# Regrouping TensorE's order in the probability stage of a fused attention and mixture-of-experts layer

### What is the reference?

```python
xn = layernorm(x)
# attention
q, k, v = (xn @ Wq.T + bq), (xn @ Wk.T + bk), (xn @ Wv.T + bv)      # each to (16, 16 heads, 256, 8)
sim = einsum('bhid,bhjd->bhij', q, k) + bias * SCALE + causal
out = einsum('bhij,bhjd->bhid', softmax(sim), v)
attn = out.transpose(...).reshape(b, n, d) @ Wo.T + bo
# experts
logits = xn @ router_weight.T + router_bias
combine = softmax over the top 4 of 8, zero elsewhere
gate, up = split(einsum('nd,ejd->nej', xn, gate_up_proj) + gate_up_proj_bias)
act = (clip(up) + 1) * min(gate, 7) * sigmoid(1.702 * min(gate, 7))
ffn = einsum('ned,ne->nd', einsum('nei,edi->ned', act, down_proj) + down_proj_bias, combine)
return x + attn + ffn
```

### Which lines change?

Both key halves of a group's values are issued in one go, between the two pairs of scores of the group two places later. Everything else of TensorE (down products, router, projections, transposes, gate and up products) goes behind the second pair; groups 0 and 1, which have no values to multiply yet, keep a down product between their pairs. One down product moves from behind the last group's values into the loop. ScalarE's copy of a group's result moves between the two exponents.

```diff
-            def weigh_values(grp, kt):
+            def weigh_values(grp):
                 b, g = divmod(grp, 4)
-                if kt == 0:
-                    pr.fill(PV)
-                    pe.wait_ge(probs_ready, probs_n.step(2))
-                for r in range(4):
-                    h, p = 4 * r + g, probs[:, (4 * grp + r) % P_SLOTS, :]
-                    mm = nc.tensor.matmul(PV.ps[32 * r:32 * r + 32, kt * P:256], ...
-                if kt == 1:
-                    mm.then_inc(PV.full, 1)
-                    freed["heads", grp] = pr.released(PV)
+                pr.fill(PV)
+                pe.wait_ge(probs_ready, probs_n.step(2))
+                for kt in range(2):
+                    for r in range(4):
+                        h, p = 4 * r + g, probs[:, (4 * grp + r) % P_SLOTS, :]
+                        mm = nc.tensor.matmul(PV.ps[32 * r:32 * r + 32, kt * P:256], ...
+                mm.then_inc(PV.full, 1)
+                freed["heads", grp] = pr.released(PV)
...
-                    first, second = units(4 * grp, 4 * grp + 2), units(4 * grp + 2, 4 * grp + 4)
-                    for u in first:
+                    for u in units(4 * grp, 4 * grp + 2):
                         prob_scores(*u)
                     if grp >= 2:
-                        weigh_values(grp - 2, 1)
-                    if grp in (0, 1, 3, 4):
+                        weigh_values(grp - 2)
+                    else:
                         down(next(late))
-                    if not last:
-                        if grp == 2:
-                            project_q()
-                        if grp == 5:
-                            transpose_combine()
-                        if grp == 7:
-                            gate_up_half(0, 1)
-                    for u in second:
+                    for u in units(4 * grp + 2, 4 * grp + 4):
                         prob_scores(*u)
-                    if grp >= 1:
-                        weigh_values(grp - 1, 0)
-                    if grp == 0:
+                    if grp in (0, 3, 4, 6):
                         down(next(late))
                     if grp == 5:
                         transpose_heads(0)
...
                         if grp == 2:
+                            project_q()
                             project_k()
                         if grp == 4:
                             gate_up_half(0, 0)
-                weigh_values(6, 1)
+                        if grp == 5:
+                            transpose_combine()
+                        if grp == 7:
+                            gate_up_half(0, 1)
+                weigh_values(6)
                 if not last:
                     project_v()
                 down(next(late))
-                weigh_values(7, 0)
-                weigh_values(7, 1)
-                down(next(late))
+                weigh_values(7)
                 transpose_heads(2)
                 down(next(late))
...
                 for grp in range(8):
-                    for u in (4 * grp, 4 * grp + 2):
-                        exponents(u)
-                    if grp:
-                        copy_heads(grp - 1)
+                    exponents(4 * grp)
+                    if grp >= 2:
+                        copy_heads(grp - 2)
+                    exponents(4 * grp + 2)
...
+                copy_heads(6)
                 copy_heads(7)
```

More of the change, by code:

```diff
@@ L452, in prob_scores @@
                                  skip_group_check=True).then_inc(s.full, 1)
-            def weigh_values(grp, kt):
+            def weigh_values(grp):
                 b, g = divmod(grp, 4)
-                if kt == 0:
-                    pr.fill(PV)
-                    pe.wait_ge(probs_ready, probs_n.step(2))
-                for r in range(4):
-                    h, p = 4 * r + g, probs[:, (4 * grp + r) % P_SLOTS, :]
[L462 to L465, removed]
-                if kt == 1:
-                    mm.then_inc(PV.full, 1)
-                    freed["heads", grp] = pr.released(PV)
+                pr.fill(PV)
[3 more added lines that the diff above has]
+                        h, p = 4 * r + g, probs[:, (4 * grp + r) % P_SLOTS, :]
+                        mm = nc.tensor.matmul(PV.ps[32 * r:32 * r + 32, kt * P:256],
+                                              v_one[:, 2 * (1 - b) + 1 - kt, h * (HD + 1):h * (HD + 1) + 32],
+                                              p[:, 256 * kt:256 + 128 * kt],
+                                              start=(kt == 0), stop=(kt == 1), tile_position=(0, 32 * r))
+                mm.then_inc(PV.full, 1)
+                freed["heads", grp] = pr.released(PV)
             def transpose_heads(q):
```

### What does the profiler show before the change?

One profiled execution on the slowest core, in us unless ns is written; L12 is line 12 of the kernel. 1 busy time (PEld: TensorE's weight loads), 2 busy tenths in 40 slices (PEclk: granted clock), 3 DMA queues, 4 the chain that ended last, 5 costly groups with the idle time before them and its releaser, 6 DMA issues.

```text
span 660.5 us, 10123 instructions
## 1 busy us (share of the span) xinstructions
PE 600.6 (91%) x3596; PEld 347.5 (53%) x3596; DVE 496.4 (75%) x1050; ACT 460.1 (70%) x717; POOL 218.9 (33%) x181
## 2 busy tenths in 40 slices
PE   4769999899998999999998999989999899989996
PEld 3545556555565555645465555655555554555543
DVE  4597876978768876888769787697876887588872
ACT  3676667866777676776768667777577767677573
POOL 4463422433224331434214342243323433043400
PEclk9798999999999999999999999999999999999999
DMA  6930006100061003400062000610015000430000
GB/s 179 322 127 16 3 1 225 49 0 3 9 216 48 2 1 100 159 15 4 0 199 74 1 2 1 225 49 2 1 42 200 17 1 2 151 107 0 3 2 16
DMA packets 27377, 42.56 MB, mean 64 GB/s; under 512 B 2504, under 2 KB 17920, under 8 KB 25152
## 3 DMA queue, kind: packets, MB, share of 16 engines
q1 hardware_dynamic: 26752, 41.76, 18.8%
q10 hardware_dynamic: 576, 0.16, 0.1%
HBM read 26.82 MB, written 2.25 MB: 44 GB/s over the span
## 4 chain that ended last, share of the span: by engine, by line
PE 70%; ACT 18%; issue 4%; DVE 3%; DMA 2%; POOL 1%; ACTq 1%; SPq 1%; DVEq 0%; POOLq 0%
PE y L418 19%; PE scores L450 8%; PE values_misc L462 7%; ACT s_buf L661 6%; ACT values_misc L630 6%; PE gate L360 4%; PE up L360 4%; PE values_misc L434 4%; PE gate L362 4%; PE gate L361 3%; PE values_misc L474 2%; PE up L362 2%; ACT scores L630 2%; PE up L361 2%; ACT u_buf L667 2%
## 5 line engine op out<-in xcount | busy, mean ns | idle before, releaser
L1080 POOL TENSOR_TENSOR aw_buf<-s_buf,comb_all 128x512 f32<-128x512 f32 x128 | 168.6, 1318 | 289.7 <-DVE s_buf L892 186.3
L906 DVE TENSOR_TENSOR probs<-scores,bias 128x384 f32<-128x384 f32 x256 | 133.9, 551 | 41.9 <-PE scores L451 38.9
L661 ACT ACTIVATE s_buf<-gate,gate_bias 128x512 f32<-128x512 f32 x128 | 88.0, 687 | 76.4 <-PE gate L362 75.7
L418 PE MATMUL y<-aw_buf,dn_t 128*128 128x512 f32 x256 | 140.8, 632 | 0.0
L685 ACT ACTIVATE probs<-probs 128x768 f32<-128x768 f32 x128 | 106.1, 846 | 46.2 <-DVE probs L906 44.7
L892 DVE SCALAR_TENSOR_TENSOR s_buf<-s_buf,u_buf 128x512 f32<-128x512 f32 x128 | 105.2, 822 | 2.6
L667 ACT ACTIVATE u_buf<-up,up_bias 128x512 f32<-128x512 f32 x128 | 87.9, 687 | 20.9 <-PE up L362 19.4
L887 DVE TENSOR_SCALAR u_buf<-u_buf 128x512 f32<-128x512 f32 x128 | 71.7, 560 | 18.8 <-ACT u_buf L667 18.8
L360 PE MATMUL gate<-xn_hi,gu_lo 128*128 128x512 f32 x128 | 78.9, 616 | 6.7 <-ACT s_buf L661 6.7
L897 DVE TENSOR_REDUCE row_max<-scores 128x2 f32<-128x512 f32 x64 | 44.2, 691 | 31.7 <-PE scores L434 31.7
L450 PE MATMUL scores<-q_rows,k_rows 32*128 32x256 f32 x256 | 64.4, 380 | 3.6 <-DVE probs L906 1.8
(11 more groups left out here) (112 smaller groups left out, 820.2 us busy)
## 6 DMA issues: line engine op xcount, KB each, us to landing
comb_all<-comb_dram SPq DMA_DIRECT2D x16, 1024.0 KB, 6.8
q_rows<-qk_hi SPq DMA_DIRECT2D x16, 256.0 KB, 4.5
k_rows<-qk_hi SPq DMA_DIRECT2D x16, 256.0 KB, 4.5
x_in<-in_x SPq DMA_DIRECT2D x8, 256.0 KB, 3.4
probs<-in_gu_t SPq DMA_DIRECT2D x8, 256.0 KB, 6.4
bias<-dist_dram SPq DMA_DIRECT2D x4, 512.0 KB, 5.3
q_rows<-qk_lo SPq DMA_DIRECT2D x8, 256.0 KB, 4.5
k_rows<-qk_lo SPq DMA_DIRECT2D x8, 256.0 KB, 4.2
```

The costliest lines, as they stand in the source:

```text
L418: nc.tensor.matmul(Y.ps[:], dn_t[:, k, :], aw_buf[:, k % AW_SLOTS, :], start=False, stop=False).then_inc(slot_free, 1)
L661: nc.scalar.activation(s_buf[:, k % SU_SLOTS, :], GATE.ps[:], ACT.Silu, bias=gate_bias[:, col:col + 1], scale=ALPHA).then_inc(GATE.free, 1)
L906: nc.vector.tensor_tensor(probs[:, u % P_SLOTS, :], s.ps[:, 0:384], bias[:, h, :], ALU.add).then_inc(s.free, 1)
L1080: nc.gpsimd.tensor_tensor(aw_buf[:, k % AW_SLOTS, :], s_buf[:, k % SU_SLOTS, :], comb_all[:, k // 2, :], ALU.mult).then_inc(weighted, 1)
```

### How long did it take before?

| | |
|---|---|
| time, median of 3 | 665.5 us (660.08 to 666.92) |
| profiled execution: time, span | 662.74 us, 660.5 us |
| PE, matmul | 600.6 us busy (91%) |
| PEld, weight load | 347.5 us (53%) |
| DVE, VectorE | 496.4 us (75%) |
| ACT, ScalarE | 460.1 us (70%) |
| POOL, GpSimd | 218.9 us (33%) |
| chain that ended last | PE 70%, ACT 18%, issue 4%, DVE 3% |
| scores' weight loads waiting for VectorE's bias adds | 26.4 us, 55 times |
| scores' weight loads, idle before put down to issue | 38.9 us, 85 times |
| VectorE's bias adds waiting for scores | 38.9 us, 66 times |
| ScalarE's exponents waiting for bias adds | 44.7 us, 65 times |
| exponents' mean time, bias add's mean time | 846 ns, 551 ns |

### What was predicted before the run?

It took TensorE's in-order work plus waits to bound the stage, with slack on VectorE and ScalarE; -0.84 - 0.55 + 1.9 - 1.2 + 0.3 = -0.4 us a tile, about 3 us in all, gave 662.5 us, between 655 and 669.

### What happened to the run time?

Change in run time: +3.5%.

The changed kernel takes 686.23 us (median of 4, 686.09 to 687.09); beside it the kernel before took 662.79 us. The ratio is 1.0351, with a 95% interval of 1.0282 to 1.042: slower by three and a half per cent, outside the range that was forecast.

A forecast was written before the change was run, and what follows sets the result against it.

The forecast's parts named there:

- TensorE's work plus waits for VectorE make the stage: From a tile's first scores to its last group's values: time is TensorE's work plus waits the new order makes.
- The sum: Change per tile in this stage: -0.84 - 0.55 + 1.9 - 1.2 + 0.3 unplaced = -0.4 us, about 3 us in all.
- The other wait for a copy: After the stage: one product fewer runs there, so the copy it hid is exposed, slightly shorter; no separate size given.
- VectorE and ScalarE have slack there: From a tile's first scores to its last group's values: the chain of waits is mostly TensorE, which hardly pauses.
- merging saves 0.84 us a tile: Values back to back take 0.79 us against 0.93 apart; six of eight groups gain 0.14 each, 0.84 us a tile.
- the fourth score of a group waits 0.2 to 0.3 us: Groups 2 to 7: it waits for VectorE to empty banks, up to 0.5 us in two; about 1.9 us a tile.
- The other side: Waits on VectorE before the fourth score reach 0.5 us in every group: +0.8 us a tile, 672 us; over 1% slower 0.15.

### Why was the prediction wrong?

The prediction was no real change, 662.5 us in 655 to 669. The changed kernel took 686.23.

**The main cause.** ScalarE works through its list in order. The change put the copy of a group's result between two exponents. In one tile's sixth group of units the copy of the fourth group's heads was possible at about 335.8 us, but ScalarE first waited for an exponent's input, ran that exponent until 337.1, and only then copied. The first transposes of heads, which the new order has right behind the second pair of scores, waited 0.85 us for it in every tile. With that one copy moved ahead of the exponent, and nothing else changed, the kernel took 667.2 us, 1.3% over the kernel before (658.4 beside it); with all copies moved it took 666.3, 0.8% over (660.7 beside it). Of a loss of 3.5%, 23 us, that takes away about 15 us with the one copy and 18 with all. The Trainium skill, page "TensorE: Matmul & The Clock Gate", section "Architectural detail: the array is 16× 32×32, not 1× 128×128", states that ScalarE's queue is strictly first in, first out; the trace agrees, with 1.50 us in which ScalarE stood idle before that exponent with the copy behind it.

**How a wait of 0.85 us becomes 15 us and more.** Directly it costs 0.8 us a tile (79.2 against 78.4 us), about 5.4 us in seven tiles. The rest is TensorE's clock: granted 1.00 in all stages of the kernel before in its profiled execution, it fell to half (1.2 GHz) in the stages of six of the changed kernel's eight tiles, 52 us in all against 13. Of two tiles, 3.4 us of half clock made one 1.1 us longer and 10.2 us the other 4.1. That such a wait can bring the fall about without the new order was shown by putting one, 0.60 us a tile, into the kernel before: it took 679.0 us against 658.4, where the wait itself accounts for 5, and the clock fell at the end of the wait in two tiles of the profiled execution. The length of a wait does not decide it. In that run the wait stood 1.0 us behind another of 0.55 us. With only the two halves of the values merged, waits of 0.91 and 0.66 us for VectorE stood 3.4 us apart in the same part of a tile's stage, and the clock fell in one tile of the profiled execution. And half of the changed kernel's ten falls began not at this wait but in the third group or right behind it, where TensorE had run the router, scores and values with pauses of at most about 0.6 us. With the copy moved, the profiled executions showed a fall there in the last tile, and else one, early on, or none. Why the later wait brought those about, these runs don't show. The Trainium skill, page "TensorE: Matmul & The Clock Gate", section "A second HAM failure mode: psum-queue depth-cycling", tells of short idles between groups of matmuls that are frequent enough to send the clock back and forth. The trace agrees as far as that goes: the clock went to half and back up to twice in a stage, with no idle of TensorE there over 0.9 us.

**Step: TensorE's work plus waits for VectorE make the stage.** This failed by what it left out. The sum had the waits of scores for VectorE, and none for ScalarE: it took the transposes of heads as work without a condition, saw that the transposes of the routing weights would lose their 0.55 us wait (they did), and did not ask what the transposes now ahead of them would wait for. The other wait for a copy, behind the last group's values, it did name; that one measured 0.58 us a tile, in place of a product that had stood there. It also counted the clock as fixed. "VectorE and ScalarE have slack there" was true of busy time and said nothing on order: ScalarE's share of the span even fell from 70% to 67%.

**Step: merging saves 0.84 us a tile.** The size of the work was right: values in one go take 0.79 us everywhere. As a gain in time it failed: with merging alone, and all other work in its old place, a tile took 78.5 us against 78.0, and waits for VectorE grew, from 0.55 to 0.91 us before the transposes of the routing weights, and from 1.8 to 7.2 us in sum before score products. In this stage TensorE and VectorE take turns through two banks, and here the work taken from TensorE came back as waits for VectorE.

**Step: the fourth score of a group waits 0.2 to 0.3 us.** It was right that it waits, and too small. A pair of scores issued together holds TensorE for 0.37 us in all; once the second has to wait for its bank, each takes 0.37 by itself, and the pair with its wait 0.79 (325.04 to 325.83) in a plain group, so 0.42 more. When spare matmuls had used up the wait ahead of the pair, it took 0.39. Over the six groups of the tile from 316.14 us the pairs took 2.9 us more than 0.37 each, where the sum had 1.9. With the copies out of the way a tile was still 0.4 us longer than before, where the sum had it 0.4 shorter; this term, 1.0 us too small, and the saving that became waits are the likely reasons.

**The other side was named, with the wrong cause.** The strongest way to a slower time was put down as longer waits for VectorE, half a microsecond in every group, at +0.8 us a tile and 672 us; by the forecast's own terms that is +0.7. Those waits did grow, but the main difference was made by one wait of 0.85 us a tile for ScalarE, which took the clock with it.

### What carries over to other kernels?

When work of an in-order engine moves, follow each moved instruction to what it waits for, and then that engine's list to what stands in front of it there; an engine that is a third idle can still hand over late because another instruction is ahead of the one that is wanted. Where TensorE is nearly always at work, allow for a new wait on it costing more than its length: here 0.6 to 0.85 us at one place in a tile cost three to four times its own time, through the clock, while other waits of 0.55 to 0.91 us left the clock up in nearly every tile. The profile's granted clock right behind the wait shows which of the two it is. Moving the one copy took the kernel from 3.5% to 1.3% over the kernel before; filling the waits with spare matmuls left it at 3.4%.

### What did the runs show of the hardware that was not expected?

- Granted clock: it fell to half behind waits of 0.60 and 0.85 us, though TensorE was at work for most of the time around them. The longest fall lasted about 14 us. It didn't come in every tile with the wait: the changed kernel's tile from 316.14 us waited its 0.85 us and kept 1.00. Nor did it come with every wait of that length: the kernel before waited 0.43 to 0.55 us for VectorE in each of seven tiles at 1.00, and with the copies ahead of the exponents a wait of 0.58 us behind the last group's values left the clock at 1.00 in seven tiles.
- Two score products on different row strips of the array (32 rows each), issued together: 0.37 us for both; issued apart, 0.37 us each. In the pair of 0.79 us the wait between them was only 0.05 us; the rest of the 0.42 us more was the lost overlap.
- Two spare products of 256 columns between scores and values: 0.43 us. Filling the wait wasn't free, though the wait was about as long: a tile at full clock grew by 0.6 us.
